# Convolution taps from TensorE to VectorE, and per-chunk coefficients for both head parities at once, in a gated-delta-rule layer

**Profiler page.** The page is one execution under the profiler, slowest core; times in us unless marked ns, Lnnn a source line. Parts: engine busy times, 40 slices in busy tenths (PEclk is TensorE's granted clock), DMA queues, the critical chain, the costliest instruction groups (busy, mean ns, idle before and its releaser), DMA issues.

```text
span 4141.3 us, 36174 instructions; the slowest of 8 cores (4119.5 to 4141.3 us)
## 1 busy us (share of the span) xinstructions
PE 1354.9 (33%) x12440; PEld 652.7 (16%) x12496; DVE 1001.2 (24%) x2223; ACT 576.8 (14%) x1641; POOL 232.2 (6%) x314
## 2 busy tenths in 40 slices
PE   0553224421133344112333441133344310343254
PEld 0121011111121111112221111021211110321011
DVE  1222200044521000444120014531100145311221
ACT  0225102221000122110001221100012210000121
POOL 2000000000100000001000000010000001000100
PEclk9775555655555566555555655555556555555576
DMA  5002112200712221018212210052221103612102
GB/s 126 0 0 51 34 27 26 25 8 10 20 26 36 46 26 21 8 11 19 36 28 49 25 17 9 9 19 41 36 39 22 18 10 24 13 31 41 41 0 82
DMA packets 284803, 114.98 MB, mean 28 GB/s; under 512 B 203280, under 2 KB 260768, under 8 KB 284608
## 3 DMA queue, kind: packets, MB, share of 16 engines
q0 software_dynamic: 139504, 70.91, 17.7%
q1 hardware_dynamic: 112224, 32.70, 3.3%
q10 hardware_dynamic: 32896, 9.05, 1.0%
HBM read 147.46 MB, written 26.08 MB: 42 GB/s over the span
## 4 chain that ended last, share of the span: by engine, by line
PE 32%; DMA 22%; DVE 20%; issue 12%; ACT 9%; ACTq 2%; POOL 1%; DVEq 1%; SPq 1%; POOLq 0%
PE pp L252 32%; DMA wring<-woT 8%; ACT dgwb L670 3%; DMA wring<-wqT 2%; DMA wring<-wvT 2%; DMA wring<-wkT 2%; DVE subtmp L964 2%; ACT rawtb L657 1%; DMA lgT<-scr_flat 1%; ACTq L275 1%; DMA scr_tc<-tcst 1%; DMA wb<-scr_w 1%; DVE cacc L971 1%; ACT xTt L460 1%; DMA x2s<-scr_x2t 1%
## 5 line engine op out<-in xcount | busy, mean ns | idle before, releaser
L252 PE MATMUL pp<-x2s,wring 128*128 128x512 bf16 x752 | 330.8, 615 | 386.9 <-DMA wring<-wqT 109.1
L252 PE MATMUL pp<-wring,oT 128*128 128x512 bf16 x240 | 113.3, 623 | 388.3 <-DMA wring<-woT 388.3
L1190 ACT ACTIVATE Sb<-Sm 128x512 bf16<-128x512 f32 x32 | 20.1, 630 | 1322.3 <-DVE Sm L1187 1322.3
L252 PEld LDWEIGHTS pp<-x2s,wring 128*128 128x128 bf16 x768 | 98.9, 138 | 599.9 <-issue 599.9
L660 DVE CAST tails<-rawtb 128x3 f32<-128x3 bf16 x96 | 16.3, 169 | 721.1 <-ACT rawtb L657 688.2
L252 PE MATMUL pp<-rawtb,dgwb 128*128 128x512 bf16 x376 | 119.8, 446 | 204.9 <-ACT dgwb L670 204.4
L252 PE MATMUL pp<-ci,xln 128*128 128x128 bf16 x384 | 79.3, 257 | 311.3 <-ACT xTt L460 254.7
L657 ACT ACTIVATE rawtb<-pp 128x512 bf16<-128x512 f32 x96 | 57.6, 600 | 854.9 <-PE pp L252 854.9
L252 PE MATMUL pp<-big,xTt 128*128 128x512 bf16 x496 | 167.6, 496 | 25.5 <-ACT xTt L460 24.2
L252 PE MATMUL pp<-stripB,stripA 16*16 16x16 bf16 x2048 | 53.9, 167 | 355.4 <-DMA stripB<-scr_t16t 305.7
L252 PE MATMUL pp<-rbf,t32t 32*32 32x64 bf16 x512 | 116.0, 227 | 83.8 <-DVE rbf L1149 83.8
(11 more groups left out here) (153 smaller groups left out, 2381.8 us busy)
## 6 DMA issues: line engine op xcount, KB each, us to landing
wring<-woT POOLq DMA_DIRECT2D x64, 512.0 KB, 5.2
x2s<-scr_x2t SPq DMA_DIRECT2D x8, 1024.0 KB, 6.5
wring<-wqT POOLq DMA_DIRECT2D x16, 512.0 KB, 5.7
wring<-wkT POOLq DMA_DIRECT2D x16, 512.0 KB, 5.7
wring<-wvT POOLq DMA_DIRECT2D x16, 512.0 KB, 5.9
out<-R SPq DMA_DIRECT2D x16, 512.0 KB, 6.1
R<-x ACTq DMA_DIRECT2D x8, 512.0 KB, 11.0
R<-x POOLq DMA_DIRECT2D x8, 512.0 KB, 9.4
```

The costliest lines, as they stand in the source:

```text
L252: return e.matmul(out, lhsT, rhs, start=start, stop=stop, tile_position=tp)
L1190: ev_cast = self.act(lambda e: e.activation(self.Sb[:], self.Sm[:], AF.Copy), deps=(e_s2,))
```

**Timings so far.**

| | before |
|---|---|
| time, median of 3 runs | 4139.6 us (4137.3 to 4148.28) |
| the profiled execution's own time | 4142.95 us |
| its span on the slowest core | 4141.3 us |
| TensorE matmuls busy | 1354.9 us (33%) |
| VectorE busy | 1001.2 us (24%) |
| ScalarE busy | 576.8 us (14%) |
| chain that ended last, by engine | PE 32%, DMA 22%, DVE 20%, issue 12%, ACT 9% |

**Task.**

```python
def attn(x):                       # x: layernorm of the stream
    q, k, v = x @ Wq.T, x @ Wk.T, x @ Wv.T
    q, k, v = (causal_dwconv(t, w, b) for t, w, b in ...)   # 4 taps per channel
    g    = log_sigmoid(x @ Wg.T)   # per token and head
    beta = sigmoid(x @ Wb.T)
    k = k / clip(norm(k), 1e-12)
    q = q * 64 ** -0.5
    # over tokens, per head:
    #   delta = v_t k_t^T - (S k_t) k_t^T
    #   S = exp(g_t) * S + beta_t * delta
    #   o_t = S q_t
    return o @ Wo.T

x = x + 0.5 * ffn(layernorm(x))    # ffn: one real 1024 x 1024 matrix, unfolded from small factors
x = x + attn(layernorm(x))
x = x + 0.5 * ffn(layernorm(x))
```

**Modification.** The taps leave TensorE: VectorE copies the projection from PSUM to `rawt` in f32, ScalarE makes the last tap with the bias, three VectorE operations add the other taps in f32, and a VectorE copy writes the strip in bf16. The diagonal weights go. The small coefficients of the preparation are computed in one round over 128 partitions; for that, the second transfer into `tcols2` puts the columns of the odd heads where the even heads' are on the upper partitions, in pieces of 8 numbers. Two waits of the preparation on the strips go with the tap matmuls' PSUM tiles. In the layernorm two small VectorE operations become one.

```diff
--- before.py
+++ after.py
@@ -221,8 +221,6 @@
         self.msk = self._alias("msk", (128, 512), F32, self.ovl3, 4096)
         self.sstb = self._alias("sstb", (128, 4 * 256), BF16, self.ovl3, 4096)
         self.ktmb = self._alias("ktmb", (128, 512), BF16, self.ovl2, 4096)
-        self.rawtb = self._alias("rawtb", (128, 516), BF16, self.rawt, 0)
-        self.dgwb = self._alias("dgwb", (128, 1024), BF16, self.ovl4, 4096)
         self.subtmp = self._alias("subtmp", (128, 4 * 16 * 15), BF16, self.ovl3, 6144)
         self.msk2 = self._alias("msk2", (128, 512), F32, self.ovl3, 6144)
         self.rbt = self._alias("rbt", (128, 512), F32, self.ovl4, 0)
@@ -401,14 +399,13 @@
                        deps=(ev3,) + tuple(self.ln_rd[par]))
         ev5 = self.act(lambda e: e.activation(co[:, 2:3], co[:, 2:3], AF.Exp,
                                               scale=-0.5), deps=(ev4,))
-        ev6 = self.dve(lambda e: e.tensor_mul(co[:, 3:4], co[:, 0:1], co[:, 2:3]),
-                       deps=(ev5,))
-        ev7 = self.dve(lambda e: e.tensor_scalar_mul(co[:, 3:4], co[:, 3:4], -1.0),
-                       deps=(ev6,))
-        self.ln_rd[par] = (ev6, ev7)
+        ev7 = self.dve(lambda e: e.scalar_tensor_tensor(
+            co[:, 3:4], co[:, 0:1], -1.0, co[:, 2:3], ALU.mult, ALU.mult),
+            deps=(ev5,))
+        self.ln_rd[par] = (ev7,)
         return self.act(lambda e, i=i, par=par: e.activation(
-            self.xln[par][:], self.Rt[i][:], AF.Identity, bias=co[:, 3:4], scale=co[:, 2:3]),
-            deps=(ev7, ev5))
+            self.xln[par][:], self.Rt[i][:], AF.Identity, bias=co[:, 3:4],
+            scale=co[:, 2:3]), deps=(ev7, ev5))
 
     SUB = 3
     NTILES = NTT
@@ -621,9 +618,6 @@
         strips = {"q": self.qcs, "k": self.kcs, "v": self.vcs}
         wbase = {"q": 0, "k": 4, "v": 8}
         self.ev_strip = {}
-        if not hasattr(self, "ev_tapmm"):
-            self.ev_tapmm = [None, None]
-            self.ev_tapev = [None, None]
         ev_conv_last = None
         for wi, w in enumerate("qkv"):
             wsrc = self.wT[w].rearrange("(j p) c -> p j c", p=128)
@@ -646,46 +640,35 @@
                         self.x2s[:, j * 512:(j + 1) * 512],
                         deps=dep0 if j == 0 else (), start=(j == 0), stop=(j == 7))
                 tl = self.tails[:, (wi * 8 + ct) * 3:(wi * 8 + ct) * 3 + 3]
-                u = wi * 8 + ct
-                dgw = self.dgwb[:, (u % 2) * 512:(u % 2) * 512 + 512]
-                dpre = [self.ev_tapmm[(u - 1) % 2] if u else None]
+                dpre = [ev_conv_last]
                 if wi == 0 and ct == 0:
                     dpre += [s.now(ET), self.ev_lgflat, self.ev_tcols,
                              s.now(EV), s.now(EA)]
-                e_pref = self.dve(lambda e, tl=tl: e.tensor_copy(
-                    self.rawtb[:, 0:3], tl), deps=dpre)
-                e_raw = self.act(lambda e, pb=pb: e.activation(
-                    self.rawtb[:, 3:3 + 512], pb[:, 0:512], AF.Copy),
-                    deps=(ev_last, self.ev_tapmm[(u - 1) % 2] if u else None))
-                self.dve(lambda e, tl=tl: e.tensor_copy(tl, self.rawtb[:, 512:515]),
+                e_pref = self.dve(lambda e, tl=tl: e.tensor_copy(self.rawt[:, 0:3], tl),
+                                  deps=dpre)
+                e_raw = self.dve(lambda e, pb=pb: e.tensor_copy(
+                    self.rawt[:, 3:3 + 512], pb[:, 0:512]), deps=(ev_last,))
+                self.dve(lambda e, tl=tl: e.tensor_copy(tl, self.rawt[:, 512:515]),
                          deps=(e_raw, e_pref))
 
                 def wc(j_, ct=ct, w=w):
                     cix = ct * 12 + wbase[w] + j_
                     return self.c_convw[:, cix:cix + 1]
                 bc = self.c_convb[:, ct * 3 + wi:ct * 3 + wi + 1]
-                ev_dg = []
-                for k in range(4):
-                    ev_dg.append(self.act(
-                        lambda e, k=k, dgw=dgw, wc=wc: e.activation(
-                            dgw[:, k * 128:(k + 1) * 128], self.c_i128[:],
-                            AF.Copy, scale=wc(k)),
-                        deps=(self.ev_cs, self.ev_tapmm[u % 2]) if k == 0 else ()))
-                pc = self.pp[2 + ct % 2]
-                ev_tap = None
-                for k in range(4):
-                    ev_tap = self.mm(
-                        pc[:, 0:512], dgw[:, k * 128:(k + 1) * 128],
-                        self.rawtb[:, k:k + 512],
-                        deps=(ev_dg[-1], e_raw, e_pref,
-                              self.ev_tapev[ct % 2]) if k == 0 else (),
-                        start=(k == 0), stop=(k == 3))
-                self.ev_tapmm[u % 2] = ev_tap
-                ev_sp = self.act(lambda e, w=w, ct=ct, strips=strips, pc=pc,
-                                 bc=bc: e.activation(
-                    strips[w][:, ct * 512:(ct + 1) * 512], pc[:, 0:512],
-                    AF.Identity, bias=bc), deps=(ev_tap,))
-                self.ev_tapev[ct % 2] = ev_sp
+                e_c0 = self.act(lambda e, wc=wc, bc=bc: e.activation(
+                    self.cacc[:], self.rawt[:, 3:515], AF.Identity, bias=bc, scale=wc(3)),
+                    deps=(e_pref, e_raw, self.ev_cs))
+                e_c1 = self.dve(lambda e, wc=wc: e.scalar_tensor_tensor(
+                    self.cacc[:], self.rawt[:, 2:514], wc(2), self.cacc[:],
+                    ALU.mult, ALU.add), deps=(e_c0,))
+                e_c2 = self.dve(lambda e, wc=wc: e.scalar_tensor_tensor(
+                    self.cacc[:], self.rawt[:, 1:513], wc(1), self.cacc[:],
+                    ALU.mult, ALU.add), deps=(e_c1,))
+                e_c3 = self.dve(lambda e, wc=wc: e.scalar_tensor_tensor(
+                    self.cacc[:], self.rawt[:, 0:512], wc(0), self.cacc[:],
+                    ALU.mult, ALU.add), deps=(e_c2,))
+                ev_sp = self.dve(lambda e, w=w, ct=ct, strips=strips: e.tensor_copy(
+                    strips[w][:, ct * 512:(ct + 1) * 512], self.cacc[:]), deps=(e_c3,))
                 self.ev_strip[(w, ct)] = ev_sp
                 ev_conv_last = ev_sp
         self.ev_strip_done = ev_conv_last
@@ -726,8 +709,11 @@
             ch = sl * SLAB + chl
             ev_tc2a = self.dma(QA, self.tcols2[chl % 2][0:64, :], self.scr_tc[ch],
                                deps=(self.ev_tcols,) + tuple(self.ev_tc2rd[chl % 2]))
-            ev_tc2 = (ev_tc2a,
-                      self.dma(QA, self.tcols2[chl % 2][64:128, :], self.scr_tc[ch]))
+            ev_tc2 = (ev_tc2a, self.dma(
+                QA, self.tcols2[chl % 2][64:128, :].rearrange(
+                    "p (b c) -> p b c", c=32)[:, :, 0:8],
+                AP(self.scr_tc.tensor, self.scr_tc.offset + ch * 64 * 96 + 8,
+                   [[96, 64], [32, 3], [1, 8]])))
             ev_lgt = self.dma(QA, self.lgT2[:],
                               self.scr_flat[0][:, ch * 64:ch * 64 + 64],
                               deps=(self.ev_lgflat,) + tuple(self.ev_lgt_rd))
@@ -749,8 +735,7 @@
                         ppV[:, pa * 64:pa * 64 + 64],
                         self.c_selb[:, pa * 128:(pa + 1) * 128],
                         self.lgs[:, k3 * 64:k3 * 64 + 64],
-                        deps=(e_h, self.ev_ppV_rd, bd.get("pO2"),
-                              self.ev_strip[("v", 7)])
+                        deps=(e_h, self.ev_ppV_rd, bd.get("pO2"))
                         if pa == 0 and k3 == 0 else (),
                         start=(k3 == 0), stop=(k3 == 2))
             self.ev_bc_prev = ev_bc
@@ -762,8 +747,7 @@
                 r0 = hr(h)
                 dep = (self.ev_strip[("k", h // 2)],)
                 if h == 0:
-                    dep += (self.ev_ppK_rd, bd.get("pO1"),
-                            self.ev_strip[("v", 6)])
+                    dep += (self.ev_ppK_rd, bd.get("pO1"))
                 ev_kt.append(self.mm(
                     ppK[r0:r0 + 64, (h // 2) * 64:(h // 2) * 64 + 64],
                     self._kc(h, chl, self.kcs), self.c_i64d[r0:r0 + 64, :],
@@ -789,40 +773,35 @@
                 self.ccv(chl, 5), self.lgrow[:].rearrange(
                     "p (g x) -> p g x", g=8)[:, :, 63], AF.Exp),
                 deps=ev_lg + (ev_lnrn,))
-            ev_ms, ev_Es, ev_khs, ev_ts, rdt = [], [], [], [], []
-            for par in range(2):
-                def tc(c0, par=par, chl=chl):
-                    base = c0 + 8 * par
-                    return self.tcols2[chl % 2][par * 64:par * 64 + 64, base:base + 8]
-                cp = lambda sl_, par=par, chl=chl: self.ccp(chl, sl_, par)
-                ee1 = self.dve(lambda e, tc=tc, cp=cp: e.scalar_tensor_tensor(
-                    cp(8), tc(0), -1.0, tc(64), ALU.mult, ALU.add),
-                    deps=ev_tc2 + (ev_lnrn,))
-                ev_m = self.dve(lambda e, tc=tc, cp=cp: e.tensor_add(
-                    cp(1), cp(8), tc(32)), deps=(ee1,))
-                ev_e1 = self.act(lambda e, cp=cp: e.activation(cp(8), cp(1), AF.Exp),
```

(51 more changed lines are left out.)

**Estimate beforehand.** The prediction took latencies on the chain of waits, with no engine near full, to set the time. Projection -122, clock +15, preparation -52 and layernorm -12 sum to -171 us, so 3969 us, range 3930 to 4035.

**Outcome.** Faster: a run takes 4.4% less time than it did.

| | before | after |
|---|---|---|
| time, median | 4139.15 us | 3957.51 us (3951.18 to 3964.56) |
| ratio | | 0.9562 (95% interval 0.9549 to 0.9574) |
| span of the slowest core in the profile | 4141.3 us | 3949.6 us |

A forecast was written before the change was run, and what follows sets the result against it.

The forecast's parts named there:

- Projection, load: Projection stage, a pair's second unit: the weight load, issued straight after the projection, saves 3.1 us per pair, 48 pairs.
- Projection, convolution: Projection stage, a pair's first unit: the new VectorE and ScalarE chain, about 4.5 us, lies bare and costs 0.55 us more.
- TensorE's clock: Projection stage: with the taps gone TensorE works less, some projections may stay longer at the lower clock; +15 us allowed.
- Preparation: Preparation's coefficient chain: one round instead of two saves 1.6 us per chunk, 32 chunks, -52 us; the 8-element transfer stays hidden.
- Layernorm: Layernorm: one small VectorE operation less, 0.18 us plus its hand-over, on 48 tiles, -12 us.
- The rival: Weight loads: VectorE, busy during GpSimd's issue, stretches each by 5 us, giving back 240 us, so 4209 us; slower given 0.03.

**Why the prediction was right.**

The prediction was 3969 us, range 3930 to 4035; measured were 3957.5 against 4139.2 before. The main cause is that the weight loads are issued earlier: the mean time from the end of a pair's projections to the issue of the next load fell from 3.99 to 0.60 us, on 44 pairs, 149 us. When only this was taken back (the load held until the second VectorE tap), the kernel took 4109 us, and the projection stage went from 904 to 1052 us. When only this was put into the kernel before, that one took 3997 us.

- **Projection, load.** The prediction had 3.1 us per pair for the load that no longer waits for the tap matmuls; it measured 3.39, because in some 30% of the units the four taps took about 1.88 us, at a granted TensorE clock of 0.50 (1.2 GHz), and not the 1.04 of the unit that was read, where it was 1.00 (2.4 GHz). It counted 48 pairs, but the first load of each of the four slabs has no unit of its slab before it, so 44. The two errors cancel by luck: 48 x 3.1 and 44 x 3.39 are both 149.
- **Projection, convolution.** The prediction had the new chain 0.55 us longer where it lies bare; it measured 0.72 (4.34 to 5.06). Its terms add up to 4.2 to 4.5 us, and it went on with 4.5; from the start of its copy out of PSUM to the next projection, a pair of the kernel after (607.26 to 612.21 us) took 4.95. The ScalarE tap took 0.82 us against 0.63, each of the three VectorE taps 0.76 against 0.69, and the hand-over from the last copy to the projection 0.25 against the 0.08 that was put for every step. The old convolution was also slower on average than in the one unit whose rows were read, by 0.30, and that made up for most of it. In 48 pairs the longer chain costs 35 us. So the move of the taps as such is a loss: the kernel with the early load and TensorE taps had a projection stage of 879 us, the changed kernel one of 904.
- **TensorE's clock.** The +15 us allowed for more time at the lower of the clock's two levels had no row behind it and was too much. The granted clock of the first slab's projection stage did fall, from 0.62 to 0.58, but the eight matmuls of a pair's second projection only grew from 3.48 to 3.55 us on average, 3 us in all. Most projections already ran at the lower level before: two thirds of them took over 3.5 us, four fifths after, and one of 3.59 us had a granted clock of 0.50, as one of 3.58 us had after. The four terms (-149, +35, +3, -2 for the load itself) make -113; the stage measured -119, and the 6 us left, at the ends of the stage, weren't split further.
- **Preparation.** With the per-token coefficients computed in one round over 128 partitions instead of two over 64, -52 was predicted and -51 measured; with the two rounds and their whole transfer put back in the changed kernel, the stage took 52 us more. The transfer in 8-element pieces stayed hidden.
- **Layernorm.** For one small VectorE operation less on each of 48 tiles, -12 was predicted; the three stages with a layernorm give -12.5, and +11 with the two operations put back. The time of that kernel, 3965 us, has an interval that overlaps with that of the change, so this term rests on the traces.
- **The total** lies 11.5 us above the measured time. In part that is luck: the convolution's cost was put 9 us too low and the clock's allowance 12 us too high.
- **The rival**, that VectorE's work would stretch each load by 5 us, didn't happen: issue to the next projection took 6.07 us on average after and 6.12 before. VectorE and GpSimd do meet, but it was VectorE that waited, as told below.

What stays open is small: the solve 5.5 us shorter and the chain of states 4.2 us longer. These stages' instructions weren't changed; over all kernels that were run the solve lay between 475 and 480 us and the chain of states between 985 and 997, and no run was made to tell scatter from an effect there.

**What to carry to other kernels.**

A wait for everything that an engine was given so far ties a transfer to work that never touches its buffer; look for it before moving that work to another engine. Here the wait was on the projections and the taps, only the projections read the ring, and naming them alone gave 3.5% in a small edit, while moving the taps away freed the load and at the same time lengthened the convolution. The wait left is still wider than the data asks: the ring has two slots, so the slot that a load fills was last read by the pair before the one just projected. Waiting for that pair alone should start the load earlier still; no run here tried it. When a chain has no full engine, count what is bare on it per repetition and how many repetitions have it, and take the mean over many units rather than one unit's rows: here the unit that was read had its taps at the full clock, and 30% of the units had not.

**What the runs showed of the hardware.**

**VectorE waits for GpSimd's issue of a load.** In the kernel after, the copy of three columns into `tails` took 0.17 us in a pair's first unit and had a median of 0.49 in the second. On all eight cores, each of the 440 such copies that met no issue of a load took 0.17; the 328 that met one had the median of 0.49. Timeline of the kernel after, 596.5 to 603 us:

```profile
597.00 0.69 DVE L649 COPY rawt<-pp 128x512 f32<-128x512 f32 x1 [3.74 <-PE pp L250]
597.44 0.88 POOL L273 DMA_DIRECT2D wring<-wqT  x1 [17.80 <-PE pp L250]
...
597.80 0.49 DVE L651 COPY tails<-rawt 128x3 f32<-128x3 f32 x1
```

The copy ends at 598.29, just before GpSimd's issue does (598.32); the copy out of PSUM that was under way when the issue began kept its 0.69. With the load held back the issue met the cast to bf16 instead: that took about 0.69 us in second units and 0.43 in first ones, and the `tails` copy was back at 0.17. The Trainium skill, page "SBUF — State Buffer", section "Who interferes with whom", says that VectorE copies between SBUF tiles in a two-port mode and GpSimd hold a shared pair of ports in turn, and that the one which starts later waits. The trace agrees (0.49 us against 0.17), with VectorE as the one that waits; which mode the copies ran in it doesn't show. The Trainium skill, same page, section "SBUF: two separate sides", warns of the other order, in which the load starves; here no load got longer (6.07 us against 6.12), and the wait lay beside the load, off the chain.

**Passes with per-partition operands took longer than the like passes without.** Groups by form of the first slab, the kernel before, 580 to 1060 us, and behind it the kernel after, 566 to 789 us (mean ns is the number behind the busy time):

```profile
L657 ACT ACTIVATE rawtb<-pp 128x512 bf16<-128x512 f32 x24 | 14.4, 600 | 269.4 <-PE pp L252 269.4
...
L685 ACT ACTIVATE qcs<-pp,cconvb 128x512 bf16<-128x512 f32 x8 | 5.5, 687 | 14.4 <-PE pp L252 14.4
```

```profile
L658 ACT ACTIVATE cacc<-rawt,cconvb,cconvw 128x512 f32<-128x512 f32 x24 | 19.5, 813 | 315.8 <-DVE rawt L649 315.8
L661 DVE SCALAR_TENSOR_TENSOR cacc<-rawt,cconvw,cacc 128x512 f32<-128x512 f32 x24 | 18.0, 752 | 14.5 <-ACT cacc L658 14.5
```

On ScalarE, 600 ns without such an operand, 687 with a bias column, and 813 with bias and scale columns (629 for an exponential of the same size from SBUF without); on VectorE 752 against 692. Sources, starts and types differ too between these passes, so the rows don't prove that the operands are the cause; the sizes are what the sum should have had.
